# Another shape for the pieces of weights that the forward stage loads

## The chip, the cores and the metric

The kernel runs on all 8 cores of one Trainium2 chip, one launch. The metric is the device time of the slowest core in microseconds (us). Every core computes layer 0's forward transform over the whole input and reads all of layer 0's weights; the later layers are divided over the cores by image.

## The reference, cut to what matters

A volume `x` of 64 x 64 x 64 positions with 32 channels, in float32, goes through four residual layers of the form `x = x + conv(group_norm(x))`. The change touches layer 0 alone:

```python
X = jnp.fft.rfftn(x, s=(127, 127, 127), axes=(0, 1, 2), norm='ortho')
oc1 = jnp.einsum('dhwi,iodhw->dhwo', X[:16, :16, :16, :], w1)
# oc2, oc3, oc4: the other three corners, with w2, w3, w4
y = jnp.fft.irfftn(out_ft, s=(127, 127, 127), axes=(0, 1, 2), norm='ortho')[:64, :64, :64]
```

The weights w1 to w4 are complex, 32 x 32 x 16 x 16 x 16 each: 64 tiles of 2 MB, 128 MB in all. Layer 1 is a spline, layer 2 a 3 x 3 convolution of signs, layer 3 a two-dimensional spectral layer.

## The kernel before

**Forward stage** (`phase_forward`, 0 to about 220 us). The 64 planes of the volume are taken as 32 images of two planes, 1 MB each. For each image SP loads it into one of five buffers (L304), VectorE takes its group statistics (`bn_stats`, L422, closed by a sum at L425), ScalarE and GpSimd subtract the mean, TensorE transforms over h (L485) and w (L496), VectorE scales the result (L411), and SP stores it to DRAM as `spectra`, four stores of 64 KB an image (L297). Two of the five image buffers are halves of `once`, two are halves of weight buffer 4, and one is a buffer of its own. The statistics of an image pass through TensorE's queue (L472), so that TensorE's speed bears on VectorE's pace.

**What the stage fetches on the side.** The depth stage needs weights and the spectra of all images. So SP's queue, in an order written out by hand, also issues three kinds of transfer between the images and stores:

- *Pieces of weights* (`load_piece`, L247): a quarter of a tile of 2 MB, so 512 KB. Sixteen of them fill weight buffers 0 to 3, one at each of the steps 2, 3, 5, 7, 9, 10, 12, 14, 16, 17, 19, 21, 23, 24, 26 and 28; `PIECE_AT` holds these steps, and a step is about one image. Four more fill buffer 4 in the last steps, when its images are done, and four fill `once`, the last of these at the head of the depth stage.
- *Read-backs* (`read_back`, L212) of a quarter of the spectra in four cuts of 512 KB, at steps 12 to 15, 20 to 23 and 28 to 31. A cut is 32 partitions, every fourth one, with 4096 elements each; in DRAM its 32 rows lie 64 KB apart.
- *Small reads* (`read_few`, L228) of the last images' spectra, 128 KB each, after the last steps, issued by SP and ScalarE.

All that SP issues goes through one queue, shown as q1.

**Depth stage** (`phase_depth`). It turns the spectra (L632, L651), multiplies by the weights (L670) and transforms back. Its first six tiles are those that the pieces have filled; the others are loaded whole (`load_weights`, L243), 58 loads of 2 MB, each as soon as a buffer is free. A later stage (`phase_images`) computes layers 1 to 3.

A tile of weights is 128 partitions by 4096 float32, so 16 KB a partition, stored in DRAM in that order. No instruction waits for a single piece: `loaded` waits for the whole count of a buffer's semaphore, 16 for each of the four pieces.

Of the kernel before, what the change touches and what calls it, by code (L numbers as in the profile page):

```python
# [180 lines left out]
class Layer0:  # L181
# [61 lines left out]
        eng.dma_start(self.weights_of(half)[:, :], self.weights[half]).then_inc(self.w_in[self.place(half)[0]], 16)  # L243

    def load_piece(self, eng, half, piece):
        cols = slice(piece * (4096 // self.PIECES), (piece + 1) * (4096 // self.PIECES))
        eng.dma_start(self.weights_of(half)[:, cols], self.weights[half][:, cols]  # L247
                      ).then_inc(self.w_in[self.place(half)[0]], 16)

    def loaded(self, half):  # L250
# [1688 lines left out]
```

## Time and profile before

| | |
|---|---|
| time, median of 3 runs | 973.52 us (971.04 to 974.25) |
| profiled execution | 966.7 us |
| its span, slowest core (core 6) | 964.9 us |
| spans of the eight cores | 950.2 to 964.9 us |
| PE, DVE, ACT, POOL busy on core 6 | 713.0, 592.6, 346.1, 177.5 us |
| DMA | 227.90 MB in 66595 packets, mean 236 GB/s |
| HBM read, written | 191.69 MB, 17.83 MB |

PE is TensorE's matmuls (PEld its loads of weights), DVE VectorE, ACT ScalarE, POOL GpSimd, SP the engine that issues most transfers; SPq and ACTq are issues of transfers by these. A line such as L247 is one of the kernel's source. "Busy" leaves out waits and the issuing of transfers. The granted clock (PEclk) is TensorE's, as a fraction of full speed. The DMA share is the mean busy share of a core's 16 DMA engines. A transfer is cut into packets, and the rows on packets count those that are under a size. "Landing" is the time from a transfer's issue to its semaphore. Times within the execution are counted from the start of the core's span.

### The profile page before, as it was taken

The page shows a single profiled execution, that of the slowest core. Times are in us where ns is not written, and L with a number is a line of the kernel's source. Part 1 is how long each engine was busy: PE and PEld are TensorE (multiplying, and loading weights), DVE is VectorE, ACT ScalarE, POOL GpSimd, SP SyncE. Part 2 cuts the span into 40 slices and gives each one's busy share as a digit, 9 for nine tenths or more (in the row PEclk, how much of TensorE's full clock was granted, in tenths as well). Part 3 has the DMA queues.
Part 4 walks back from the last instruction along what each step waited for, and adds up shares of the span by engine and source line. Part 5 has one row for each costly group of instructions (what it writes and reads, how often), then busy time and mean ns, then how long its engine had stood idle before and what let it go on. Part 6 is the DMA issues. An engine that isn't in the chain of part 4 may idle for free. (4 is left out here: it accounts for less than half of the span.)

```text
span 964.9 us, 17627 instructions; the slowest of 8 cores (950.2 to 964.9 us)
## 1 busy us (share of the span) xinstructions
PE 713.0 (74%) x6858; PEld 498.3 (52%) x6858; DVE 592.6 (61%) x1610; ACT 346.1 (36%) x641; POOL 177.5 (18%) x158
## 2 busy tenths in 40 slices
PE   3999999991874565666665655545699999997877
PEld 3999898981542233333333333333245544566766
DVE  4899888851793356765555577425498787733113
ACT  3687766750221011111111111001687665723111
POOL 2555554430110000000000000005032224100000
PEclk9999989995786777776777768767799999999889
DMA  8799999985699999999999999644373334442342
GB/s 271 200 274 268 309 291 300 328 227 172 202 326 324 349 328 337 338 346 337 325 345 344 339 334 339 242 120 132 97 216 94 97 89 131 135 121 70 87 145 119
DMA packets 66595, 227.90 MB, mean 236 GB/s; under 512 B 18352, under 2 KB 42928, under 8 KB 53584
## 3 DMA queue, kind: packets, MB, share of 16 engines
q1 hardware_dynamic: 58272, 216.41, 70.6%
q0 software_dynamic: 2368, 6.03, 2.2%
q10 hardware_dynamic: 5872, 4.33, 1.6%
q8 instruction: 55, 0.90, 0.4%
q14 instruction: 28, 0.23, 0.1%
HBM read 191.69 MB, written 17.83 MB: 217 GB/s over the span
## 5 line engine op out<-in xcount | busy, mean ns | idle before, releaser
L670 PE MATMUL B_pm<-L_w,B_sz 128*32 128x256 f32 x2016 | 179.5, 519 | 138.2 <-DMA L_w<-in_L_conv_w 125.7
L670 PEld LDWEIGHTS B_pm<-L_w,B_sz 128*32 128x32 f32 x2016 | 80.4, 141 | 219.7 <-issue 106.8
L622 DVE TENSOR_TENSOR B_cross<-B_pm,L_diag 128x1024 f32<-128x1024 f32 x64 | 78.4, 1224 | 144.2 <-PE B_pm L670 143.1
L485 PE MATMUL A_ph<-A_fh,A_xn 128*128 128x68 f32 x1024 | 132.0, 285 | 0.0
L485 PEld LDWEIGHTS A_ph<-A_fh,A_xn 128*128 128x128 f32 x1024 | 130.1, 203 | 2.9
L587 ACT ACTIVATE B_sz<-B_pd 32x256 f32<-32x256 f32 x128 | 47.9, 374 | 223.5 <-PE B_pd L651 220.7
L627 DVE TENSOR_REDUCE B_r<-B_cross 128x128 f32<-128x1024 f32 x64 | 78.1, 1220 | 2.2
L579 POOL COPY B_t<-L_modes 128x1024 f32<-128x1024 f32 x15 | 15.6, 1042 | 326.1 <-PE B_pd L651 326.1
L496 PE MATMUL A_pz<-A_rows,A_fw 128*128 128x272 f32 x256 | 71.2, 424 | 0.5 <-ACT A_rows L352 0.5
L1256 ACT ACTIVATE C_square<-C_wk,K_shut 128x2048 f32<-128x2048 f32 x32 | 62.9, 1992 | 7.1 <-DVE C_wk L1405 7.1
L352 ACT ACTIVATE A_rows<-A_ph 128x340 f32<-128x340 f32 (+1 forms) x96 | 43.9, 469 | 55.9 <-PE A_ph L485 55.9
L1632 PE MATMUL C_pu<-C_square,K_cb 128*32 128x512 f32 x384 | 53.1, 622 | 9.1 <-DVE C_ub L1418 4.9
L587 ACT ACTIVATE B_y<-B_py 128x128 f32<-128x128 f32 x32 | 8.9, 278 | 137.5 <-PE B_py L682 137.2
L651 PE MATMUL B_pd<-L_fd,B_t 128*128 128x128 f32 x256 | 39.9, 319 | 22.7 <-DVE B_t L632 22.7
L496 PEld LDWEIGHTS A_pz<-A_rows,A_fw 128*128 128x128 f32 x256 | 49.4, 203 | 9.7 <-ACT A_rows L352 0.7
L651 PEld LDWEIGHTS B_pd<-L_fd,B_t 128*128 128x128 f32 x256 | 36.8, 229 | 33.1 <-issue 33.1
L638 DVE COPY B_sz<-B_pd 32x256 f32<-32x256 f32 x120 | 50.8, 423 | 5.1 <-PE B_pd L651 1.4
L1639 PE MATMUL C_pf<-C_square,K_ca 128*32 128x512 f32 x384 | 52.3, 612 | 0.0
L422 DVE BATCH_NORM_STATS2 A_bn<-L_once 128x6 f32<-128x128 f32 x224 | 44.6, 279 | 10.8 <-DMA L_once<-in_x 10.7
L363 ACT ACTIVATE A_xn<-L_once,A_minus_mean 128x128 f32<-128x128 f32 x112 | 46.9, 505 | 10.6 <-DVE A_minus_mean L453 10.6
L1256 ACT ACTIVATE C_square<-C_four,K_shut 128x2048 f32<-128x2048 f32 x16 | 31.9, 1995 | 38.7 <-DVE C_four L1405 38.7
L411 DVE TENSOR_TENSOR A_z<-A_pz,A_rstd 128x272 f32<-128x272 f32 x64 | 36.7, 653 | 12.9 <-issue 8.2
(179 smaller groups left out, 1081.9 us busy)
## 6 DMA issues: line engine op xcount, KB each, us to landing
L_w<-in_L_conv_w SPq DMA_DIRECT2D x58, 2048.0 KB, 27.9
L_once<-in_x SPq DMA_DIRECT2D x14, 1024.0 KB, 11.0
L_w<-in_x SPq DMA_DIRECT2D x12, 1024.0 KB, 14.2
L_w<-in_L_conv_w SPq DMA_DIRECT2D x20, 512.0 KB, 10.2
spectra<-A_z SPq DMA_DIRECT2D x126, 64.0 KB, 7.1
A_x<-in_x SPq DMA_DIRECT2D x6, 1024.0 KB, 13.3
L_modes<-spectra SPq DMA_DIRECT2D x12, 512.0 KB
C_copies<-C_xt SPq DMA_DIRECT2D x40, 128.0 KB, 4.1
```

Source lines behind the costliest of these rows:

```text
L363: ins = act.activation(XN[s % 2][:, g * 128:g * 128 + 128].rearrange("p (c w) -> p c w", c=2), X[s % BUFS].rearrange("p (w g c) -> p g c w ...
L485: ins = pe.matmul(P_h[b][:, (g - lo) * width:(g - lo + 1) * width], XN[n % 2][:, g * 128:g * 128 + 128], fh[:, :], start=True, stop=True)
L496: ins = pe.matmul(P_z[n % 2][half][:, 0:8 * PAIR * KHP], fw[:, ri, :], rows[n % 2][:, half * 8:half * 8 + 8, ri], start=(ri == 0), stop=(r ...
L587: return act.activation(dst, src, ACT.Copy)
L622: dve.tensor_tensor(cross[:], P_m[half][:, :].rearrange("p (n b) -> p n b", b=8), l0.diag[:].unsqueeze(1).broadcast_to([128, 128, 8]), ALU ...
L627: dve.tensor_reduce(R[t % 2][:, 2 * half:2 * half + 2].rearrange("p k s o -> p (k s o)"), cross[:], AX_X, ALU.add).then_inc(s_r, 1)
L638: operands(dve, lambda d, s: dve.tensor_copy(d, s), 1, t // 2 + 1)
L651: ins = pe.matmul(P_d[:, kg * 128:kg * 128 + 128], T[:, 4 * kg:4 * kg + 4].rearrange("p h c -> p (h c)"), l0.fd[:, :], start=True, stop=True)
L670: ins = pe.matmul(P_m[half][kg * 32:kg * 32 + 32, at:at + 256], SZ[kw % 2][:, 2 * half + k2, hh * 4 + kg, 2 * s:2 * s + 2] .rearrange("p r ...
L1256: act.activation(QK[n % 4], WK[n % 3], ACT.Square, bias=shut[:, n % KG:n % KG + 1]).then_inc(s_q, 1)
L1632: ins = pe.matmul(PU[w4 * C:w4 * C + C, :], CB[:, g], QK[n % 4][:, w4 * 512:w4 * 512 + 512], start=(g == 0), stop=(g == KG - 1), tile_posi ...
L1639: ins = pe.matmul(PF[w4 * C:w4 * C + C, :], CA[:, g], QK[n % 4][:, w4 * 512:w4 * 512 + 512], start=(g == 0), stop=(g == KG - 1), tile_posi ...
```

## The change

`load_piece` divides a tile the other way. Before, piece `p` of four was all 128 partitions with the columns `1024 p` to `1024 p + 1023`, so 128 runs of 4 KB, 16 KB apart in DRAM. After, it is the partitions p, p + 4, p + 8 and so on with all 4096 columns, so 32 runs of 16 KB, 64 KB apart. Four pieces still cover the tile, each has 512 KB, and the order of issue, the semaphores and their counts are the same.

```diff
     def load_piece(self, eng, half, piece):
-        cols = slice(piece * (4096 // self.PIECES), (piece + 1) * (4096 // self.PIECES))
-        eng.dma_start(self.weights_of(half)[:, cols], self.weights[half][:, cols]
+        eng.dma_start(self.weights_of(half)[piece::self.PIECES], self.weights[half][piece::self.PIECES]
                       ).then_inc(self.w_in[self.place(half)[0]], 16)
```

## Rows read from the trace of the kernel before

**Rows 1.** Table of cores: span, mean granted clock of TensorE.

```profile
core 0: 950.2 us, clock 0.860
...
core 6: 964.9 us, clock 0.847
```

**Rows 2.** Core 6 by stretch: PE, PEld, DVE, ACT, POOL busy (instructions), PEclk, DMA share, GB/s.

```profile
80.00:100.00 20.00, 20.00 (x150) 18.76 (x148) 19.50 (x101) 16.67 (x42) 11.92 (x8) 1.00 0.99 270
100.00:120.00 20.00, 17.73 (x135) 16.63 (x134) 16.35 (x83) 14.76 (x37) 9.47 (x6) 1.00 1.01 310
120.00:140.00 20.00, 20.00 (x125) 18.43 (x126) 17.35 (x87) 12.90 (x32) 9.48 (x6) 0.83 0.99 285
...
160.00:180.00 20.00, 17.99 (x113) 16.55 (x112) 16.05 (x80) 12.44 (x31) 7.69 (x6) 0.83 1.00 319
...
340.00:600.00 260.00, 161.05 (x1586) 88.92 (x1584) 160.02 (x270) 38.51 (x109) 10.19 (x10) 0.74 1.00 338
```

**Rows 3.** Timeline of VectorE, core 6, L425 alone: start us, length us, instruction.

```profile
43.02 0.19 DVE L425 TENSOR_TENSOR A_sums<-A_bn 128x16 f32<-128x16 f32 x1
...
99.40 0.19 DVE L425 TENSOR_TENSOR A_sums<-A_bn 128x16 f32<-128x16 f32 x1
...
200.72 0.19 DVE L425 TENSOR_TENSOR A_sums<-A_bn 128x16 f32<-128x16 f32 x1
```

**Rows 4.** The same instruction on core 0, image 5 and image 31.

```profile
41.06 0.19 DVE L425 TENSOR_TENSOR A_sums<-A_bn 128x16 f32<-128x16 f32 x1
...
193.69 0.19 DVE L425 TENSOR_TENSOR A_sums<-A_bn 128x16 f32<-128x16 f32 x1
```

**Rows 5.** Waits of VectorE in 100:120, then 160:180 us: total, times, longest.

```profile
DVE A_bn L422 <- DMA L_w<-in_x: 3.3, 1, 3.3
...
DVE A_bn L422 <- DMA L_once<-in_x: 3.1, 1, 3.1
```

**Rows 6.** Timeline of TensorE before and after the first late image.

```profile
113.36 2.05 PE L496 MATMUL A_pz<-A_rows,A_fw 128*128 128x272 f32 x8
...
122.54 3.93 PE L496 MATMUL A_pz<-A_rows,A_fw 128*128 128x272 f32 x8
```

**Rows 7.** Loads of images (L304): issue to landing, 41:67, then 70:120 us.

```profile
DMA to landing us min/median/max: 8.4/8.6/11.5
...
DMA to landing us min/median/max: 9.3/14.0/16.9
```

**Rows 8.** Issues by SP (L247 pieces, L212 read-backs): ns min/median/max, first and last us.

```profile
L247 SPq DMA_DIRECT2D L_w<-in_L_conv_w x20: 384/550/1469, 16.6 to 211.9; - x20
...
L212 SPq DMA_DIRECT2D L_modes<-spectra x12: 454/512/842, 86.9 to 204.2; - x12
```

**Rows 9.** DMA packets from 36:38 us (with queue 1), then 73:75, 23.5:25, 13:22 us.

```profile
DMA packets 60, 0.25 MB, mean 123 GB/s; under 512 B 0, under 2 KB 0, under 8 KB 60
...
q1 hardware_dynamic: 60, 0.25, 100.7%
...
DMA packets 128, 0.34 MB, mean 169 GB/s; under 512 B 10, under 2 KB 56, under 8 KB 123
...
DMA packets 121, 0.54 MB, mean 363 GB/s; under 512 B 16, under 2 KB 16, under 8 KB 93
...
DMA packets 414, 2.93 MB, mean 326 GB/s; under 512 B 49, under 2 KB 57, under 8 KB 57
```

**Rows 10.** DMA packets from 200:202 us, with queue 1.

```profile
DMA packets 122, 0.49 MB, mean 244 GB/s; under 512 B 19, under 2 KB 93, under 8 KB 95
...
q1 hardware_dynamic: 122, 0.49, 83.3%
```

**Rows 11.** Timelines of SP and VectorE: a piece, the first refill, the first depth operand.

```profile
69.16 1.47 SPq L247 DMA_DIRECT2D L_w<-in_L_conv_w  x1
...
248.00 0.33 SPq L243 DMA_DIRECT2D L_w<-in_L_conv_w  x1
...
237.76 0.69 DVE L632 COPY B_t<-L_modes 128x1024 f32<-128x1024 f32 x1 [15.38 <-DMA L_modes<-spectra]
```

## The prediction

> **What bounds the kernel now.** I began with the table of cores: core 6 ends last, 14.7 us after core 0 [rows 1]. Next came busy time and DMA share by stretch of core 6 [rows 2]. From 80 to 100 us two resources are nearly full at once: VectorE is busy 19.5 of 20 us and the DMA share is 0.99. From 100 us on VectorE falls to 16.4, 17.4 and (160 to 180 us) 16.1 us of 20 while the DMA stays full. So the limit passes from VectorE to the DMA at about 100 us. The depth stage (340 to 600 us) has its DMA share at 1.00 and 338 GB/s: it is a stream of weights, and it ends earlier only if it starts earlier.
>
> The pace of VectorE shows what the DMA costs. The instruction that closes the statistics of an image (L425) comes at 43.02 us for image 5 and at 99.40 for image 15, so 5.64 us an image, and at 200.72 for image 31 [rows 3]. The 26 images from 5 to 31 take 157.7 us; at 5.64 they would take 146.6. So **11.1 us** are lost on core 6. On core 0 the same 26 take 152.6 us, so 6.0 us are lost [rows 4].
>
> Who is late: VectorE waits 3.3 us for an image in 100 to 120 us and 3.1 us in 160 to 180 [rows 5], together 6.4. The rest, 4.7, comes behind these waits and from TensorE: the eight matmuls over w take 2.05 us before the first late image and 3.93 us after it [rows 6], and the granted clock of the stretches 120 to 140 and 160 to 180 us is 0.83 [rows 2], a mixture of the levels 2.4 and 1.2 GHz. With two such falls, I count 2.35 us for each. A late image thus costs about 3.2 us directly and as good as 2.4 through the clock.
>
> Why images are late: they are loaded in the same queue of SP as the pieces, the stores and the read-backs. An image lands 8.6 us after its issue (median) up to 67 us, and 14.0 us after it (up to 16.9) from 70 to 120 us [rows 7]. A backlog has grown.
>
> **The change, part by part.** All 24 pieces (L247: 20 into the buffers of `L_w`, issued from 16.6 to 211.9 us [rows 8], then 4 into `L_once`) change their shape. The bytes (512 KB), the buffer, the semaphore and its count, the place in SP's queue and all waits stay. A piece was 128 runs of 4 KB, 16 KB apart in DRAM; it becomes 32 runs of 16 KB, 64 KB apart.
>
> *SP's issue time.* A piece takes 0.55 us to issue (median, 0.38 to 1.47), a read-back (L212), which has exactly the new shape (every fourth partition, 16 KB each, 64 KB apart in DRAM), 0.51 (0.45 to 0.84) [rows 8]. That is 24 times 0.04, or 1 us of SP's time over the whole stage, with 1.47 - 0.45 as the most for one piece, and SP is not what is waited for: its transfers queue behind others for 8 us and more. Zero.
>
> *Cost of a piece now.* From 36 to 38 us the packets are all of 4 KB: 60 packets fill 100.7% of 16 engines at 123 GB/s, so one takes 0.54 us; from 73 to 75 us, 67 of 128 packets are of 4 KB and the rate is 169 GB/s [rows 9]. The first piece was quick: with 77 of its packets among 121, 363 GB/s [rows 9]. So 512 KB (0.524 MB) cost 4.3 us at worst, 3.1 us at 169 GB/s, and 1.4 us at best. The images, in runs of 8 KB, move at 326 GB/s with a full share [rows 9]: 1.6 us for as much. A DMA engine that is as busy and moves a third of the bytes is being held up per packet, and the small, regularly spaced runs are what sets these packets apart.
>
> *Cost of a piece after.* The nearest rows are the read-backs. From 200 to 202 us, 27 of 122 packets are of 16 KB and carry nine tenths of the bytes: 244 GB/s at a share of 83.3% [rows 10]. That is 2.15 us of time, or, times 0.833, 1.8 us of full engines, per 512 KB. The depth stage moves whole rows of 16 KB at 338 GB/s [rows 2]: 1.55 us. I take **1.8 us**, as the read-back has the same partitions and spacing, and keep 1.55 and 2.15 as ends.
>
> The read-back's 32 partitions also kept 83.3% of the time of all 16 engines filled [rows 10], so such a load is not confined to a part of them. The Trainium skill, "SBUF — State Buffer", section "Door 1: The DMA port swizzle", says that DMA bandwidth depends on how many of 16 ports a transfer's partitions reach, and gives 32 adjacent ones half the ports. Taken that way the new piece would cost 3.2 us, an estimate from half of the images' 326 GB/s; by the page's port formula, though, every fourth partition reaches all 16 ports and nothing is lost. The row's 244 GB/s is well over that half, 163.
>
> *What a saving is worth.* Up to 67 us images land in 8.6 us [rows 7] and VectorE keeps its pace, so what the four pieces before 69 us save only becomes idle DMA time: zero. The four pieces from the one at 69.16 us [rows 11] to 100 us lie in the growing backlog. At 3.1 us each they would save 1.3, together 5.2; but 169 GB/s is one dip in stretches of 270 GB/s on the whole [rows 2], so I take 3.5. That covers the first wait of 3.3 and with it 2.35 us of clock. Then images are asked for 5.65 us earlier. The five pieces that follow before the second late image lie where the rate is 285 to 319 GB/s [rows 2]. I put them at 2.3 us, between the 1.6 of the images and 3.1: five times 0.5 is 2.5. Against 3.3 + 2.35 + 3.1 = 8.75 us of lateness up to the second wait stand 3.5 + 2.5 = 6.0. So 2.75 us of the second wait stay, and its 2.35 us of clock too. Core 6 gains 11.1 - 2.75 - 2.35 = 6.0 us. Core 0 lost only 6.0; its like may gain about 3.5.
>
> *The end of the forward stage.* After its last image VectorE waits 15.38 us, until 237.76, for what is read back of the last images [rows 11]. Nothing waits for a piece there, but four pieces stand in SP's queue among the last stores and reads. Their cost now is open there. At 3.1 us each against 1.8, four would give back 5.2 us if all of it were on the path; at the 1.6 us of the images against 2.15 they would cost 2.2. The last reads are of few partitions each, and I expect these to set the end, so I take zero and count 1.5 us either way as likely.
>
> *The depth stage* passes the start on: its first refill is issued at 248.00 [rows 11], after which the DMA is full at 338 GB/s. If a pair's quick and slow core draw on one source, the mean of 6.0 and 3.5 passes, 4.75 us. I take **5.0 us**. Sum: the profiled execution took 966.7 us (span 964.9), so 961.7; it was 6.8 us under the median of 973.5, so the median becomes **968.5 us**, and 0.3% of it, 2.9 us, is about what such a measurement can tell from no change.
>
> **Rivals.**
> 1. *Relief of the queue, as above* (0.55): 961 to 970.6, likeliest 968.5. At its best all 11.1 us and 1.5 of the end go: 973.5 - 12.6 = 960.9.
> 2. *Nothing moves* (0.26): 973.5, within 2.9. The engines wait for DRAM that all cores draw on at once, and then the pattern matters little: the first piece ran at full rate in the same 4 KB shape [rows 9], which speaks for it; 123 GB/s against 326 within 30 us of each other speaks against. Or the saving falls where there is slack.
> 3. *The new pieces are slower* (0.19). All 16 engines begin 32 long runs with a regular spacing of 64 KB, and if they meet at the same memory, or in pairs at one partition group, a piece costs twice the image rate, 3.2 us, against 2.3 to 3.1 now. Over the nine pieces in the backlog that is four times 0.1 and five times 0.9, 4.9 us of a queue that is full, and one more fall of the clock at 2.35: 7.25 us, so 980.8. It decides from a new piece of about 2.7 us on (the mean of 3.1 and 2.3), where the queue breaks even. Against it: 2.15 us at the read-back.
>
> **Range.** Case 1 gives 961 to 970.6, case 2 up to 976.4; case 3's lesser half reaches 979. I give 961 to 979, which leaves out the far ends of case 3 and a gain beyond the tail. Case 1 alone: 962 to 970.6.
>
> **What would show it.** Right: packets under 8 KB fall by 3,072 (24 pieces by 128) and 768 of 16 KB come in, the rate of 123 GB/s near 37 us is gone, images issued from 100 to 160 us land in 11 to 14 us, VectorE waits for at most one image after 100 us, one of the two stretches at clock 0.83 is gone, and L243 begins 3 to 8 us earlier on every core. Wrong: new dips of the same depth at the pieces; landing times above 17 us; or an earlier end of the forward stage with the refill still at 248. What would defeat the sum is a backlog made of something else than pieces, the images themselves or the 64 KB stores, in which case a piece at any price is not what comes too late.

## The result and the profile after

The changed kernel took 966.60 us at the median beside 970.98 us for the kernel before on the same chip: a ratio of **0.9949, interval 0.9931 to 0.9966**, so 5.0 us or 0.5% faster. Two later comparisons of the same kernel gave 0.9976 (0.9955 to 0.9997) and 0.9975 (0.9956 to 0.9995), about 2.4 us each. The three together say about 0.9965, or some 3 us; the true gain may well be nearer to that than to the first figure. The ratios, here and in what follows, leave out executions in which one die was disturbed, while the two medians take in all of them, so that their own difference is 4.4 us.

The table of cores for the profiled execution, which took 972.3 us and so was one of the slower ones, has the quick and the slow core exchanged in the pairs 0 and 1, 2 and 3, 4 and 5; of cores 6 and 7, core 6 is the slow one in both:

```profile
core 0: 965.2 us, clock 0.858
core 1: 956.0 us, clock 0.863
...
core 6: 970.4 us, clock 0.843
core 7: 960.5 us, clock 0.850
```

Against [rows 1] it shows how little one execution's span says about 3 us: core 6 is 5.5 us later here, core 0 15 us. I therefore rest on what precedes the end, and on means over the eight cores of several profiles.

The page's line on packets confirms the change of shape: 50512 packets under 8 KB instead of 53584, that is 3,072 fewer, and 2,304 fewer in all, since 768 of 16 KB came in, at the same 227.90 MB:

```profile
DMA packets 64291, 227.90 MB, mean 235 GB/s; under 512 B 18352, under 2 KB 42928, under 8 KB 50512
```

Busy time of core 6 by stretch, the columns those of [rows 2]:

```profile
80.00:100.00 20.00, 20.00 (x154) 18.96 (x154) 19.52 (x99) 16.67 (x41) 10.74 (x8) 1.00 1.00 297
100.00:120.00 20.00, 20.00 (x148) 18.72 (x147) 19.58 (x103) 15.56 (x39) 11.95 (x7) 1.00 1.03 328
120.00:140.00 20.00, 20.00 (x157) 19.04 (x156) 19.51 (x100) 16.10 (x40) 10.20 (x8) 1.00 0.98 305
...
160.00:180.00 20.00, 17.76 (x112) 16.22 (x110) 14.98 (x78) 11.11 (x28) 7.03 (x6) 0.83 1.03 318
...
340.00:600.00 260.00, 159.04 (x1568) 89.11 (x1567) 160.02 (x271) 38.78 (x109) 10.43 (x10) 0.75 1.00 335
```

From 80 to 140 us the same full DMA moves 297, 328 and 305 GB/s instead of 270, 310 and 285, and VectorE stays at 19.5 of 20 us up to 140 us. The clock keeps its upper level from 120 to 140 us (1.00 instead of 0.83). From 160 to 180 us the stage is no better than before: VectorE at 15.0 us (16.1 before), clock 0.83. The first late image is gone, the second is not.

The images' landing time on core 6 (L303, the old L304), from 41 to 67, from 70 to 120 and from 120 to 165 us:

```profile
DMA to landing us min/median/max: 6.8/7.0/8.2
...
DMA to landing us min/median/max: 8.1/11.2/13.4
...
DMA to landing us min/median/max: 12.6/15.6/16.8
```

The first two answer to 8.6 and 14.0 us in [rows 7]. Even the loads from 41 to 67 us land 1.6 us sooner. The third has this counterpart in the kernel before:

```profile
DMA to landing us min/median/max: 14.2/15.0/17.0
```

So by 165 us the backlog is back where it was: on this core it is delayed, not abolished. VectorE's waits of core 6 between 100 and 200 us (total, times, longest):

```profile
DVE A_z L410 <- issue: 3.3, 2, 2.2
DVE A_bn L421 <- DMA L_w<-in_x: 2.0, 1, 2.0
DVE A_dev L430 <- PE A_pmv L471: 1.7, 1, 1.7
DVE A_bn L421 <- DMA L_once<-in_x: 1.5, 2, 0.9
```

Three waits for images, 3.5 us together, stand where [rows 5] have one of 3.3 and one of 3.1; all three end between 151 and 167 us. L424 (the old L425) comes at 41.85 us for image 5 and at 194.27 for image 31:

```profile
41.85 0.19 DVE L424 TENSOR_TENSOR A_sums<-A_bn 128x16 f32<-128x16 f32 x1
...
194.27 0.19 DVE L424 TENSOR_TENSOR A_sums<-A_bn 128x16 f32<-128x16 f32 x1
```

That is 152.4 us for the 26 images, 5.8 over the pace of 5.64, where [rows 3] gave 11.1. Then part of this is given back: the first operand of the depth stage, 237.76 us in [rows 11], is at 236.14 after a longer wait, and the first refill is issued at 246.39 instead of 248.00:

```profile
236.14 0.69 DVE L631 COPY B_t<-L_modes 128x1024 f32<-128x1024 f32 x1 [18.68 <-DMA L_modes<-spectra]
...
246.39 0.36 SPq L243 DMA_DIRECT2D L_w<-in_L_conv_w  x1
```

### The profile page after: what moved, and what is told of

It reads as the page before. It is cut to its first block and busy times, and to the rows that moved or that the text cites. A ratio compares the mean times of both kernels' runs of the same rounds, so it can differ in the third digit from the quotient of the medians.

```text
span 970.4 us, 17619 instructions; the slowest of 8 cores (952.3 to 970.4 us)
## 1 busy us (share of the span) xinstructions
PE 709.5 (73%) x6850; PEld 495.3 (51%) x6858; DVE 592.1 (61%) x1610; ACT 345.9 (36%) x641; POOL 177.5 (18%) x158
## 2 busy tenths in 40 slices
DMA packets 64291, 227.90 MB, mean 235 GB/s; under 512 B 18352, under 2 KB 42928, under 8 KB 50512
## 5 line engine op out<-in xcount | busy, mean ns | idle before, releaser
L669 PE MATMUL B_pm<-L_w,B_sz 128*32 128x256 f32 x2016 | 182.1, 525 | 144.3 <-DMA L_w<-in_L_conv_w 137.8
L1631 PE MATMUL C_pu<-C_square,K_cb 128*32 128x512 f32 x384 | 53.1, 622 | 10.3 <-DVE C_ub L1417 5.6
L1255 ACT ACTIVATE C_square<-C_four,K_shut 128x2048 f32<-128x2048 f32 x16 | 31.9, 1996 | 38.8 <-DVE C_four L1404 38.8
L410 DVE TENSOR_TENSOR A_z<-A_pz,A_rstd 128x272 f32<-128x272 f32 x64 | 36.7, 654 | 12.2 <-issue 9.2
## 6 DMA issues: line engine op xcount, KB each, us to landing
A_x<-in_x SPq DMA_DIRECT2D x6, 1024.0 KB, 12.8
```

The source lines that it names most:

```text
L669: ins = pe.matmul(P_m[half][kg * 32:kg * 32 + 32, at:at + 256], SZ[kw % 2][:, 2 * half + k2, hh * 4 + kg, 2 * s:2 * s + 2] .rearrange("p r ...
L1255: act.activation(QK[n % 4], WK[n % 3], ACT.Square, bias=shut[:, n % KG:n % KG + 1]).then_inc(s_q, 1)
L1631: ins = pe.matmul(PU[w4 * C:w4 * C + C, :], CB[:, g], QK[n % 4][:, w4 * 512:w4 * 512 + 512], start=(g == 0), stop=(g == KG - 1), tile_posi ...
```

## The experiments

Each further kernel was timed beside the kernel before, on the same chip. For all of them I read the same marks from the timelines of all eight cores and took the mean: the time lost against 5.64 us an image between images 5 and 31; the interval from the statistics of image 31 (L425) to the first operand of the depth stage (L632), here "end"; and the time of this operand. "Landing" is the mean over the cores of the median landing time of pieces issued from 100 to 150 us, and of images there.

| kernel | ratio (95%) | lost us | end us | operand at us | landing: piece, image us |
|---|---|---|---|---|---|
| before | 1 | 8.7 | 38.4 | 236.0 | 12.4, 15.1 |
| before, again | 0.9983 (0.9961 to 1.0005) | 7.6 | 38.3 | 234.7 | 12.1, 14.9 |
| changed | 0.9949 (0.9931 to 0.9966) | 4.2 | 39.8 | 232.8 | 10.3, 13.4 |
| changed, again | 0.9976 (0.9955 to 0.9997) | 2.4 | 39.8 | 230.4 | 9.9, 12.9 |
| changed, third | 0.9975 (0.9956 to 0.9995) | 1.9 | 39.4 | 229.9 | 9.8, 12.7 |
| only the body new | 0.9953 (0.9929 to 0.9977) | 2.3 | 39.1 | 229.9 | 9.6, 12.7 |
| only the tail new | 1.0006 (0.9982 to 1.0030) | 8.6 | 39.6 | 237.0 | as before, 15.2 |
| thin pieces | 0.9901 (0.9871 to 0.9932) | -0.2 | 39.6 | 227.8 | 5.4, 8.9 |
| runs of 8 KB | 0.9969 (0.9948 to 0.9991) | 1.7 | 39.2 | 229.6 | 9.9, 12.8 |
| 4 KB, no gaps | 0.9957 (0.9936 to 0.9979) | 0.8 | 38.1 | 227.4 | 8.9, 11.9 |
| 4 KB, no gaps, in order | 0.9945 (0.9923 to 0.9967) | 4.8 | 39.1 | 232.4 | 10.5, 13.7 |
| 4 KB, 20 KB apart | 0.9947 (0.9924 to 0.9970) | 3.4 | 38.1 | 229.8 | 10.3, 13.3 |
| 16 KB, no gaps | 0.9948 (0.9930 to 0.9966) | 3.2 | 38.8 | 230.9 | 10.1, 13.1 |
| 32 adjacent partitions | 1.0105 (1.0076 to 1.0134) | 6.2 | 46.2 | 240.9 | 12.2, 14.5 |

The two kernels "4 KB, no gaps" issue the same transfers and differ only in which data lie where, yet their losses are 0.8 and 4.8 us. So a difference of 4 us in this column between two single profiles proves nothing; the three profiles of the change against two of before, 1.9 to 4.2 against 7.6 and 8.7, do not overlap. The "end" scatters too, by 1.0 us between those two kernels (38.1 and 39.1).

**The two kernels again.** Of the kernel before only an empty line is new.

> The kernel before with an empty line added, for a second profile and as the measure of chance. Every theory: ratio 0.998 to 1.002; the cores lose about 8.7 us on the mean against VectorE's pace, as in the first profile. If this mean is 5 us or less here, the loss is not a property of the kernel and the explanation falls.

The loss is 7.6 us, over the 5 us at which the explanation would have fallen, and the ratio has 1 in its interval: the loss is a property of the kernel.

> The changed kernel once more, for a second profile and as the measure of the other shapes on the same chip. Relief of the queue: ratio 0.993 to 0.997; the eight cores lose about 4 us against VectorE's pace between image 5 and image 31, where the kernel before lost 8.7 on the mean, and start the depth stage 3 to 4 us earlier. Rival (nothing moves, the first result was chance): ratio 0.998 to 1.002 and no steady difference in either number.

> The changed kernel beside these three, as their measure. Ratio 0.994 to 0.998, mean loss of the eight cores 2 to 4.5 us.

The loss fell to 2.4 and 1.9 us and the depth stage's operand came 4.4 us earlier over the means (231.0 against 235.4). The gain holds, at half of the first ratio's size. The second ratio, 0.9976, lies outside the 0.993 to 0.997 expected and a little short of the rival's 0.998; what separates the two cases are the loss and the operand, which both moved, and intervals that leave out 1 in all three measurements.

**Which pieces: the body or the tail.**

```diff
     def load_piece(self, eng, half, piece):
+        if half < self.EARLY:      # the other kernel: half >= self.EARLY
+            eng.dma_start(self.weights_of(half)[piece::self.PIECES], self.weights[half][piece::self.PIECES]
+                          ).then_inc(self.w_in[self.place(half)[0]], 16)
+            return
```

> The sixteen pieces of the body have the new shape, the eight of the last steps are as before. Relief of the queue: the whole gain, 0.993 to 0.997, and the mean loss 4 to 5 us. Rival (the end): 1.000.

> Only the eight pieces of the last steps (buffer 4 and the image buffers) have the new shape; the sixteen before them are as before. Relief of the queue: nearly nothing, 0.998 to 1.001, since the late images all come before; the loss stays at 8 to 9 us. Rival (the gain comes from the end of the stage): 0.995.

The body alone gives the whole gain (0.9953, loss 2.3 us where 4 to 5 were expected); the tail alone gives none (1.0006, loss 8.6 us). That the gain comes from the end of the stage is refuted. The end is 1.2 us longer with the new tail, but 0.8 us longer with the new body and the old tail, and 1.3 with thin pieces and the old tail: that the shape of the tail's pieces costs anything is not shown.

**A piece that is nearly free.**

```diff
         cols = slice(piece * (4096 // self.PIECES), (piece + 1) * (4096 // self.PIECES))
+        if half < self.EARLY:
+            cols = slice(piece * (4096 // self.PIECES), piece * (4096 // self.PIECES) + 128)
...
+                if 4 <= n < 20:
+                    to, part = divmod(n - 4, 4)
+                    pool.memset(l0.w_buf[to][:, part * 1024 + 128:part * 1024 + 1024], 0.0)
```

> The sixteen pieces of the body load an eighth of their columns (64 KB); GpSimd writes zeros over the rest, 0.9 us more for it in each of 16 steps. This leaves out seven eighths of the first four tiles. It bounds what a free piece would give. Relief of the queue: no image is late any more, the mean loss falls from 8.7 to about 0 to 1, and the ratio is 0.990 to 0.993. Rival (images and stores make the backlog by themselves): the loss stays at 5 us or more.

No image is late on any core: the loss is gone (-0.2 us), and images issued from 100 to 150 us land in 8.8 us (median, core 0):

```profile
DMA to landing us min/median/max: 7.4/8.8/9.4
```

So it is the pieces that tip a nearly full queue over, not the images and stores by themselves. The change removes about two thirds of the loss that a free piece would remove (8.2 to 2.8 us, against 8.2 to -0.2); in the time of the whole kernel it is nearer to a third, 0.35% against 0.99%, for the thin pieces also move 7 MB less.

**What made the old shape dear: number of packets, gaps, or partitions.**

```diff
+        rows, cols = slice(piece % 2, None, 2), slice(piece // 2 * 2048, piece // 2 * 2048 + 2048)
+        eng.dma_start(self.weights_of(half)[rows, cols], self.weights[half][rows, cols]
```

> A piece is every second partition with half of the columns: 64 runs of 8 KB, 16 KB between starts doubled to 32 KB. If a cost per packet sets a piece's price, this lies between the two kernels, ratio 0.996 to 0.999, with a mean loss of about 6 us. If what matters is whole rows of 16 KB alone, it is like the kernel before (1.000); if anything above 4 KB will do, it equals the change (0.995).

Runs of 8 KB, 32 KB apart where each starts, do as well as 16 KB (0.9969, loss 1.7 us). The middle that a price per packet forecast did not come; that anything over 4 KB would do is borne out.

```diff
+        dense = self.weights[half][piece * 32:piece * 32 + 32].rearrange("p (c f) -> (p c) f", c=4)
+        eng.dma_start(self.weights_of(half)[:, cols], dense
```

> The SBUF side of the kernel before (128 partitions, runs of 4 KB), but the source of a piece is 512 KB without gaps in DRAM instead of 4 KB in every 16. The tiles then hold the weights in a mixed order; nothing else is left out. If the regular gaps in DRAM make the 4 KB packets slow, this is as quick as the change or quicker (0.993 to 0.996) and its 4 KB packets near 37 us take about 160 to 250 ns instead of 540. If the number of packets makes them slow, it equals the kernel before (1.000) and they take as long.

The packets and partitions are those of the kernel before, the gaps are gone, and the gain is there (0.9957): it is not the number of packets. On the slowest core of the profile, core 5, pieces issued from 100 to 150 us land in 9.2 us; in the kernel before (the second row, core 6) in 12.7:

```profile
DMA to landing us min/median/max: 7.9/9.2/10.8
```

```profile
DMA to landing us min/median/max: 11.6/12.7/13.6
```

```diff
+        start = (half * 128 * 4 + piece) * 1024
+        spaced = self.weights.rearrange("t p c -> (t p c)")[start:start + 128 * 5120].rearrange("(p f) -> p f", f=5120)
+        eng.dma_start(self.weights_of(half)[:, cols], spaced[:, 0:1024]
```

> The SBUF side of the kernel before (128 partitions, runs of 4 KB), but the runs start 20 KB apart in DRAM instead of 16 KB. The tiles then hold other weights; nothing else is left out. Regular spacing at a power of two is what hurts: as quick as runs without gaps, ratio 0.994 to 0.997, 4 KB packets near 37 us at 200 to 260 ns. Any gap hurts: like the kernel before, ratio 1.000, packets at 300 to 500 ns there.

Here the runs of 4 KB have gaps, but start 20 KB apart. The ratio is 0.9947 and the landing time that of the change. So what hurts is neither 4 KB nor a gap: of the spacings tried with 4 KB runs, only 16 KB is slow.

The traces show this more sharply than the losses do. Between 15 and 150 us the packets of exactly 4 KB are those of the pieces. Their mean durations over the eight cores, in us:

| kernel | spacing of starts | from 30 to 68 | from 70 to 100 | from 100 to 150 |
|---|---|---|---|---|
| before | 16 KB | 0.36 | 0.30 | 0.24 |
| before, again | 16 KB | 0.33 | 0.29 | 0.25 |
| 4 KB, no gaps | none | 0.25 | 0.23 | 0.17 |
| 4 KB, no gaps, in order | none | 0.25 | 0.23 | 0.18 |
| 4 KB, 20 KB apart | 20 KB | 0.28 | 0.24 | 0.18 |

From 100 to 150 us no core of the three lower kernels is above 0.19 us, and none of the upper two under 0.22. From 30 to 68 us the runs without gaps take 0.25 us, at the upper end of the 0.16 to 0.25 expected near 37 us. For 20 KB, where 0.20 to 0.26 us was expected, the picture is less clean: on core 4, whose row from 36.4 to 38.4 us has 65 packets of 4 KB at a share of 83.9% in 2 us, one took 0.41 us, which is as slow as before. And the very first piece, from 15 to 30 us, was no slower at 16 KB (0.16 us a packet) than at 20 KB (0.20). So the spacing of 16 KB costs something only further on, when more is under way; why is not shown.

The Trainium skill, "DMA: Bandwidth & Descriptors", section "Latency and other measured facts", reports copies between HBM tensors slowed by row pitches of large powers of two, and infers that streams in step meet in the same memory channels. It names pitches of 2 MiB and more, for rows of 16 KiB; in this case 4 KB runs suffer at a pitch of 16 KB, and a pitch of 20 KB restores the rate. That the cause is the same is not shown here.

```diff
+        eng.dma_start(self.weights_of(half)[piece::self.PIECES], self.weights[half][piece * 32:piece * 32 + 32]
```

> The SBUF side of the change (every fourth partition, runs of 16 KB), but the source is 512 KB without gaps. The tiles then hold their rows in another order; nothing else is left out. If the spacing of 64 KB costs the changed kernel part of what it gained, packets of 16 KB near 34 us fall from 900 to 1500 ns to under 900 and the ratio is below the change's, 0.993 to 0.996. If only 4 KB runs suffer from spacing, it equals the change.

Without its spacing of 64 KB, the changed shape has a ratio of 0.9948 and a loss of 3.2 us. The change beside it on the same chip has 0.9975, and in its first measurement 0.9949. From 100 to 150 us a packet of 16 KB (those of the pieces and of the read-backs) takes 0.71 us in this kernel and in the last two profiles of the change 0.72 and 0.71; the fall to under 0.90 us near 34 us that a cost of the spacing forecast did not come on seven of the eight cores (means of 0.95 to 1.44 us). Nothing shows that 64 KB costs anything for runs of 16 KB, though the 0.3% between 0.9948 and 0.9975 can't be excluded either.

```diff
+        rows = slice(piece * 32, piece * 32 + 32)
+        eng.dma_start(self.weights_of(half)[rows], self.weights[half][rows]
```

> A piece is 32 adjacent partitions with all columns: the same runs of 16 KB, one contiguous 512 KB of DRAM, but only the part of SBUF that 32 neighbours make up. If only the number and size of runs count, it equals the change: 0.995. The Trainium skill's page SBUF - State Buffer, on the port swizzle, gives 32 adjacent partitions half the ports; by it a piece costs about 3.2 us (an estimate from half of the images' rate) and this kernel is slower than the change, ratio 1.00 to 1.01, with pieces moving at no more than about 160 GB/s where they are alone in the queue.

The same runs, laid into 32 neighbouring partitions, are the worst kernel of all: 10 us slower. It loses 6.2 us in the body, but above all the end is 46.2 us instead of 39.7; I put that down to the pieces which stand there before the last transfers, though no run changed these alone. On its core 0 VectorE waits 25.03 us where the changed kernel's core 0 (the second row) waits 16.38:

```profile
244.88 0.69 DVE L632 COPY B_t<-L_modes 128x1024 f32<-128x1024 f32 x1 [25.03 <-DMA L_modes<-spectra]
```

```profile
235.49 0.69 DVE L631 COPY B_t<-L_modes 128x1024 f32<-128x1024 f32 x1 [16.38 <-DMA L_modes<-spectra]
```

With equal run size and no gaps, only the choice of partitions differs from the kernel "16 KB, no gaps". From 100 to 150 us the packets of 16 KB, read-backs among them, take 0.93 us on the mean instead of 0.71. The direction agrees with the Trainium skill, "SBUF — State Buffer", section "Door 1: The DMA port swizzle": 32 neighbours reach half of the ports, and by its formula every fourth partition reaches all. Half the rate does not show: the packets are 1.3 times as long, and one forecast of this run failed. In a stretch of 2 us near 36 us the mean over the cores was 206 GB/s, and 188 to 246 GB/s on the four cores that moved a piece alone there, not under 160 (a coarse row, as the next section shows).

**A version for use.** The tiles of the first six loads are laid out in DRAM so that the 4 KB runs without gaps bring every weight to its place.

```diff
+        dense = self.weights[half][piece * 32:piece * 32 + 32].rearrange("p (c f) -> (p c) f", c=4)
+        eng.dma_start(self.weights_of(half)[:, cols], dense
...
+    first = slice(0, Layer0.RING + 1)
+    tiles[first] = tiles[first].reshape(-1, 128, 4, 1024).transpose(0, 2, 1, 3).reshape(-1, 128, 4096)
```

> All 128 partitions, runs of 4 KB from a source without gaps, with the first six tiles laid out in DRAM so that every weight arrives where it belongs: the whole reference is computed. Relief of the queue: like the experiment with mixed weights, ratio 0.993 to 0.997 to the kernel before and equal to the change or up to 2 us under it, with a mean loss of 1 to 2 us against VectorE's pace.

It has a median of 963.67 us and a ratio of 0.9945 (0.9923 to 0.9967); the change beside it on the same chip has 964.25 us and 0.9975 (0.9956 to 0.9995). It beats the kernel before. From the change it can't be told apart, and its loss of 4.8 us missed the forecast of 1 to 2.

## Why the prediction was right, and where it missed

The forecast was 968.5 us from 973.5, 5.0 us faster; the first measurement gave 5.0, the later ones about 2.4. Range, direction and mechanism held; several terms did not have the size given, and that the first figure agrees to the digit is luck.

- *The bound.* Right. With thin pieces the loss is gone, and with new pieces in the body alone the whole gain appears. VectorE's pace sets the stage as long as images arrive.
- *SP's issue time.* Right to put it at zero; the median went from 550 to 532 ns.
- *The price of an old piece.* Too high: 3.1 us at 169 GB/s. By the durations of its packets (128 of them on 16 engines) a piece took 2.3 to 2.4 us of full engines from 70 to 100 us and 1.9 to 2.0 from 100 to 150, where 2.3 was assumed. The size was taken from a moment that does not stand for the shape. The 123 GB/s of [rows 9] was called the effect of small, regularly spaced runs. The trace of before shows a second condition. Core 0 issued the same piece at 33.10 us, core 1 at 35.32; 2 to 4 us after their own issues the rows are these (core 0, then core 1):

```profile
DMA packets 121, 0.54 MB, mean 272 GB/s; under 512 B 14, under 2 KB 14, under 8 KB 95
```

```profile
DMA packets 70, 0.29 MB, mean 143 GB/s; under 512 B 0, under 2 KB 0, under 8 KB 70
```

  The row of core 0 also holds 26 packets of 8 KB of the next image, but the piece itself lands sooner too, in 5.2 against 6.1 us. In each of the four pairs the core that is later is the slower one (143, 145, 139 and 113 GB/s against 272, 219, 190 and 168). And the sign "the rate of 123 GB/s near 37 us is gone" was wrong: in the third profile of the change core 6 shows as low a rate with packets of 16 KB alone:

```profile
DMA packets 13, 0.21 MB, mean 106 GB/s; under 512 B 0, under 2 KB 0, under 8 KB 0
...
q1 hardware_dynamic: 13, 0.21, 52.2%
```

  The share there is 52.2%, not 100.7%: packets are counted by their start, and those of 16 KB are long beside 2 us, so that such a row is too coarse for a price.

  That two cores of a pair contend there is how I read these rows; no run here kept one of them still. What the change did lower is the landing time under load: a piece issued from 100 to 150 us lands in 10.0 us on the mean of the three profiles instead of 12.2, an image in 13.0 instead of 15.0.
- *The price of a new piece.* Bounded by the read-back, and about right: less the read-backs, its packets come to 1.7 to 2.0 us of full engines from 70 to 100 us and 1.4 from 100 to 150, against 1.8. Every fourth partition was safe, as argued; 32 neighbours would not have been. The rival's mechanism, a slower load by the partitions chosen, exists: it belongs to a shape next to this one.
- *The saving in the body.* Right in its pattern on core 6: the first late image and its clock fall went, the second stayed with its own. Of 11.1 us 5.3 went there, against 6.0 forecast. Over the eight cores, the mean fell from 8.2 us (8.7 and 7.6) to 2.8 (4.2, 2.4, 1.9), so by 5.4, against 4.75. But two terms were too large. A piece before 100 us saves some 0.6 us of full engines (2.35 less 1.75), not 0.9. And the pieces that could delay the second late image were four, not five: that image was issued at 144.29 us and landed at 161.32, and the fifth piece was issued only at 157.77. Redone with 4 times 0.6 and 4 times 0.55, the forecast's own sum gives an estimate of 4.6 us for core 6; the 5.3 measured lie between the two. The sign "VectorE waits for at most one image" did not come: there are three short waits instead of two long ones. TensorE's eight matmuls over w still take 3.48 us for seven of them after the second late image, and 2.05 for eight before it:

```profile
163.38 2.05 PE L495 MATMUL A_pz<-A_rows,A_fw 128*128 128x272 f32 x8
172.10 3.48 PE L495 MATMUL A_pz<-A_rows,A_fw 128*128 128x272 f32 x7
```

- *The early pieces are worth zero.* Not borne out as a statement on the queue: images from 41 to 67 us land in 7.0 us instead of 8.6 on core 6, and in 7.8 instead of 8.5 on the mean over the cores. Image 5 itself comes 0.4 us earlier on the mean. Whether the early savings reach the end no run here separates.
- *The end of the stage.* Put at zero with 1.5 us either way; it measured +1.3 us (39.7 against 38.4 on the mean), within the bound. Most of this also appears where the tail's pieces are old (+0.8 and +1.3, see above), so it goes with the earlier last image rather than with the pieces' shape.
- *What passes on.* The operand comes 4.4 us earlier (5.4 less 1.3, and 0.4 from image 5, within rounding), the first refill 4.2 us (240.6 against 244.8). "3 to 8 us earlier on every core" was wrong: on core 6 it is 1.6 us, and core 0's comes later, at 244.0 instead of 241.0, in that profile. Of these 4.2 us the three ratios show 5.0, 2.3 and 2.4. Whether a part is lost in the depth stage stays open: single executions of one kernel differ by more than this there.
- *Rival 2* (nothing moves) allowed 0.3% either way. The later two measurements, 0.24% and 0.25%, lie within that, so the time alone does not refute it; that all three intervals leave out 1, and that loss, landing and operand moved each time, does. *Rival 3* did not come.

## What to carry to other kernels

When a transfer in a full queue is dear, ask about its addresses before its size: here the same 4 KB packets took 0.24 us at a spacing of 16 KB and 0.17 to 0.18 at 20 KB or with none, in the same stretch of a full queue. If fewer partitions are taken, take every fourth rather than neighbours. And before a rate from a short stretch becomes a price, look at the same stretch on the other cores: the lowest rate may be a matter of who came second.

## What was not expected of the hardware

A load of 32 neighbouring partitions cost the kernel 1.05% where every fourth partition gained 0.5% with the same runs. A shift of DRAM spacing from 16 to 20 KB alone was worth 0.5% of the whole kernel (0.3 to 0.8) and made the packets under load a quarter shorter. And the two cores of a pair, which issued the same piece 2.2 us apart, moved 272 and 143 GB/s in the stretches behind it.
